# Folding the cross-attention's query and key weights and reading layer-normalised inputs as raw sums in a decoder layer

### What is the reference?

```python
x = layernorm(x + attn(x))                       # z1 -> x1
# cross attention
q = x @ Wq + bq;  k = ctx @ Wk + bk;  v = ctx @ Wv + bv
probs = softmax(q @ k.T / sqrt(256))
x = layernorm(x + probs @ v)                     # z2 -> x2
# routed attention
q, k, v = x @ Wq.T + bq, x @ Wk.T + bk, x @ Wv.T + bv      # heads of 16
q = (q / norm(q) + query_embedding) * softplus(temperature)
h = softmax(q @ k.T / sqrt(16)) @ v
x = layernorm(x + (h * factor(gates(h))) @ Wp.T + bp)
```

### What does the change do?

The weights Wq, Wv (and bv) of the cross attention are centred over the output's or input's width so that a row's mean drops out. Wq and Wk are multiplied into one matrix once (fold), with the biases folded beside it (fold_bias). xq and xk become one product g of the context with the folded matrix, plus one row brow. x1T and x2T transpose the raw sums z1 and z2; the factor rstd (and bias) is applied by VectorE to the products: in cross_scores through shrink and row_bias, in fq, fk and fv by scaled_sum. fk is now computed by row and then transposed (fkT). The residual has its own tile x_again. The orders of all five engines are new; there are still 24 warm_again steps.

```diff
-    elif name == "xk": ... by_column(step, c_t, square["xwk"])
-    elif name == "xq": ... by_column(step, x1_t, square["xwq"])
+    elif name == "fold":                                  # tensor, once
+        pe.wait_ge(centered_done, 1)
+        for a in range(KC):
+            for k in range(KC):
+                ins = nc.tensor.matmul(bank[:, a * C:(a + 1) * C], xwk_t[:, k, a * P:(a + 1) * P],
+                                       xwq_t[:, k, :], start=(k == 0), stop=(k == KC - 1))
+    elif name == "g":
+        by_column(step, c_t, folded)
+    elif name == "brow":
+        for k in range(KC):
+            ins = nc.tensor.matmul(bank[:, 0:N], xbq_wide[:, k, :], c_t[:, k, :],
+                                   start=(k == 0), stop=(k == KC - 1))
     elif name == "x1T":
-        pe.wait_ge(layer_done[0], b + 1)
-        transposed(step, x1)
+        pe.wait_ge(z_done[0], b + 1)
+        transposed(step, x_again)
     elif name == "cross_scores":
-        ... xq_t[:, k, t * P:(t + 1) * P], xk_t[:, k, :]
+        ... x1_t[:, k, t * P:(t + 1) * P], g_t[:, k, :]
     elif name == "x2T":
-        pe.wait_ge(layer_done[1], b + 1)
-        transposed(step, x2_kept[:, b % X2_SLOTS, :, :])
+        pe.wait_ge(z_done[1], b + 1)
+        transposed(step, z[:, 1, :, :])
     elif name == "fk":
-        by_column_split(step, (x2_t_high, x2_t_low), (fw_high[1], fw_low[1]))
+        by_row_split(step, (x2_t_high, x2_t_low), (fw_high[1], fw_low[1]))
+    elif name == "fkT":
+        pe.wait_ge(fk_done, b + 1)
+        transposed(step, fk)
...
+                def scaled_sum(step, dst, bias, done):    # vector: fq, fk, fv
+                    dve.wait_ge(rstd_done[1], step[1] + 1)
+                    dve.wait_ge(*ring.is_ready(*step))
+                    for t in range(T):
+                        ins = nc.vector.scalar_tensor_tensor(dst[:, t, :], both(ring.bank(*step))[:, t, :],
+                                                             rstd[:, 1, t:t + 1], row[bias], ALU.mult, ALU.add)
     elif name == "cross_scores":                          # vector
-        nc.vector.tensor_reduce(cross_stat[:, 0, :], both(ring.bank(*step)), AX.X, ALU.max, negate=True)
+        for t in range(T):
+            ins = nc.vector.tensor_tensor_reduce(
+                out=cross_p[:, t * N:(t + 1) * N], in0=ring.bank(*step)[:, t * N:(t + 1) * N],
+                in1=row_bias[:, t, :], scale=shrink[:, t:t + 1], scalar=3.4e38, op0=ALU.add, op1=ALU.min,
+                accum_out=cross_stat[:, 0, t:t + 1])
...
 ORDER tensor, before (batch 1, from the local attention's end):
-        y:1:6 y:1:7 xv:1:0 xk:1:0 x1T:1:0 m_scores:0:0 m_scores:0:1 xq:1:0
-        m_scores:0:2 m_scores:0:3 m_turn:0:0 cross_scores:1:0 fv:0:0 m_scores:0:4 cross_turn:1:0 m_scores:0:5
-        cross_values:1:0 m_again:0:0 m_again:0:1 m_scores:0:6 m_turn:0:1 m_turn:0:2 m_scores:0:7 m_values:0:0
-        x2T:1:0 warm_again:0:0 m_again:0:2 m_again:0:3 m_turn:0:3 fq:1:0 fk:1:0
+        g:1:0 turn:1:5 y:1:3 fqT:0:0 values:1:4
+        values:1:5 turn:1:6 y:1:4 brow:1:0 values:1:6 m_scores:0:0 m_scores:0:1 turn:1:7 y:1:5 values:1:7
+        m_scores:0:2 y:1:6 y:1:7 fv:0:0 x1T:1:0 m_scores:0:3 m_turn:0:0 cross_scores:1:0 warm_again:0:0 xv:1:0
+        cross_turn:1:0 m_scores:0:4 m_scores:0:5 cross_values:1:0 warm_again:0:1 warm_again:0:2 m_turn:0:1 x2T:1:0
+        m_again:0:0 m_scores:0:6 m_again:0:1 fq:1:0 fk:1:0 m_turn:0:2 m_values:0:0 fkT:1:0
 ORDER sync, the start:
-        load:0:0 xT:0:0 pack:0:0 pack:0:1 load:0:1 pack:0:2 load:0:2 load:0:3 pack:0:3 pack:1:0 pack:1:1 load:0:4
+        pack:0:0 load:0:0 pack:0:1 xT:0:0 pack:0:2 load:0:1 pack:0:3 load:0:2 pack:1:0 pack:1:1 load:0:3 pack:1:2
```

More of the change, by code:

```diff
@@ L90 @@
[L90 to L94, removed]
@@ new lines @@
+        unit:1:4 unit:1:5 y:0:3 values:0:4 values:0:5 scores:1:0 y:0:4 turn:0:6 turn:0:7 unit:1:6 y:0:5 xv:0:0
+        values:0:6 values:0:7 scores:1:1 scores:1:2 fold_bias:0:0 y:0:6 turn:1:0 fold:0:0 y:0:7 unit:1:7 x1T:0:0
+        g:0:0 brow:0:0 unit:1:8 turn:1:1 cross_scores:0:0 scores:1:3 scores:1:4 values:1:0 cross_turn:0:0 unit:1:9
+        unit:1:10 unit:1:11 cross_values:0:0 turn:1:2 y:1:0 x2T:0:0 scores:1:5 values:1:1 values:1:2 turn:1:3 fq:0:0
+        fk:0:0 y:1:1 turn:1:4 fkT:0:0 scores:1:6 scores:1:7 values:1:3 y:1:2 g:1:0 turn:1:5 y:1:3 fqT:0:0 values:1:4
@@ L111 @@
[L111 to L120, removed]
@@ new lines @@
+        unit:1:0 norm:0:4 unit:1:1 values:0:2 norm:0:5 mask:0:6 values:0:3 split_out:0:1 norm:0:6 mask:0:7 unit:1:3
+        center:0:0 unit:1:5 norm:0:7 soft:0:0 values:0:4 mask:1:0 values:0:5 unit:1:6 xv:0:0 mask:1:1 norm:1:0
+        mask:1:2 values:0:6 norm:1:1 fold_bias:0:0 values:0:7 norm:1:2 soft:0:1 z1:0:0 unit:1:7 soft:0:2 rowb:0:0
+        cross_scores:0:0 mask:1:3 split:0:10 norm1:0:0 mask:1:4 unit:1:9 split:0:11 cross_norm:0:0 values:1:0
+        norm:1:3 unit:1:11 split:0:12 z2:0:0 x2T:0:0 mask:1:5 values:1:1 norm:1:4 values:1:2 fq:0:0 norm2:0:0 fk:0:0
@@ new lines @@
+        squares:0:0 newton:0:0 newton:0:1 norm:1:5 mask:1:6 newton:0:2 fkT:0:0 values:1:3 scaled:0:0 norm:1:6
+        mask:1:7 values:1:4 fqT:0:0 norm:1:7 values:1:5 m_max:0:0 values:1:6 m_max:0:1 values:1:7 m_max:0:2 z1:1:0
+        fv:0:0 m_max:0:3 rowb:1:0 cross_scores:1:0 norm1:1:0 cross_norm:1:0 xv:1:0 m_max:0:4 m_max:0:5 z2:1:0
+        x2T:1:0 m_max:0:6 fq:1:0 norm2:1:0 fk:1:0 squares:1:0 newton:1:0 fkT:1:0 newton:1:1 newton:1:2 scaled:1:0
+        m_max:0:7 m_back:0:0 fqT:1:0 fv:1:0 m_back:0:1 m_max:1:0 m_max:1:1 m_back:0:2 m_max:1:2 m_max:1:3 m_back:0:3
@@ L134 @@
[L134 to L138, removed]
+        split:0:0 split:0:1 xT:0:0 split:0:2 split:0:3 split:0:4 split:0:5 split:0:6 split:0:7 unit:0:2 split:0:8
@@ new lines @@
+        split:0:9 unit:0:4 exp:0:0 unit:0:8 exp:0:1 unit:0:10 turn:0:0 exp:0:2 turn:0:1 xT:1:0 exp:0:3 values:0:0
+        values:0:1 exp:0:4 split_out:0:0 turn:0:2 turn:0:3 split_out:0:1 exp:0:5 values:0:2 values:0:3 unit:1:2
+        exp:0:6 exp:0:7 turn:0:4 unit:1:4 turn:0:5 values:0:4 values:0:5 center:0:0 turn:0:6 exp:1:0 turn:0:7
+        values:0:6 values:0:7 soft:0:0 exp:1:1 split:0:10 exp:1:2 turn:1:0 soft:0:1 split:0:11 fold:0:0 brow:0:0
+        g:0:0 x1T:0:0 turn:1:1 unit:1:8 split:0:12 cross_scores:0:0 exp:1:3 values:1:0 unit:1:10 cross_turn:0:0
@@ new lines @@
+        x2T:0:0 turn:1:2 exp:1:4 values:1:1 values:1:2 turn:1:3 exp:1:5 squares:0:0 fkT:0:0 turn:1:4 values:1:3
+        exp:1:6 turn:1:5 g:1:0 fqT:0:0 values:1:4 exp:1:7 turn:1:6 values:1:5 brow:1:0 values:1:6 turn:1:7
+        values:1:7 x1T:1:0 m_turn:0:0 cross_scores:1:0 cross_turn:1:0 m_turn:0:1 x2T:1:0 m_exp:0:0 m_exp:0:1
+        m_turn:0:2 squares:1:0 m_values:0:0 fkT:1:0 m_exp:0:2 m_exp:0:3 m_exp:0:4 m_values:0:1 fqT:1:0 m_turn:0:3
+        m_exp:0:5 m_values:0:2 m_exp:0:6 m_turn:1:0 m_exp:0:7 m_values:0:3 m_exp:1:0 m_turn:1:1 m_exp:1:1 hT:0:0
@@ L169, in banked @@
         return [(name, b, 2 * i), (name, b, 2 * i + 1)]
-    if name in ("x1T", "x2T", "fqT", "hT", "unit", "values", "xk", "xv", "xq", "fq", "fk", "fv",
-                "cross_scores", "cross_turn", "cross_values", "m_turn", "m_values", "m_back", "gate_logits", "ffn"):
+    if name in ("x1T", "x2T", "fqT", "hT", "unit", "values", "xv", "fq", "fk", "fv",
+                "cross_scores", "cross_turn", "cross_values", "fold", "fold_bias", "g", "brow", "fkT", "m_turn", "m_values", "m_back", "gate_logits", "ffn"):
         return [step]
@@ L216, in decoder_layer @@
         cross_ws = sb("cross_ws", P, 3, KC, C)
-        square = {n: cross_ws[:, j, :, :] for j, n in enumerate(("xwq", "xwk", "xwv"))}
+        xwq_t, xwv, xwk_t = (cross_ws[:, j, :, :] for j in range(3))
+        folded = xwk_t
         fw_high, fw_low = ([sb(f"{n}_{part}", P, KC, C, dtype=F32R) for n in ("fwq", "fwk", "fwv")]
@@ L251, in decoder_layer @@
         rstd = sb("rstd", P, 3, T)
-        x1, out_s = z[:, 0, :, :], z[:, 2, :, :]
+        x_again, out_s = z[:, 0, :, :], z[:, 2, :, :]
+        x1 = sb("x1", P, T, C)
+        std = sb("std", P, T)
+        shrink = sb("shrink", P, T)
         x2_kept = sb("x2_kept", P, X2_SLOTS, T, C)
-        xk_t = sb("xk_t", P, KC, N)
+        g_t = sb("g_t", P, KC, N)
+        mean_sums, mean_low = sb("mean_sums", P, 2 * KC + 1), sb("mean_low", P, 2 * KC + 1)
+        xbq_wide = sb("xbq_wide", P, KC, P)
+        bias_fold = sb("bias_fold", P, 2 * KC + 1)
+        row_bias = sb("row_bias", P, T, N)
+        brow = row_bias[:, T - 1, :]
         c_t = sb("c_t", P, KC, N)
         x1_t = sb("x1_t", P, KC, N)
-        xq_t = sb("xq_t", P, KC, N)
+        fk = sb("fk", P, T, C)
         xv = sb("xv", P, T, C)
-        xbq_scaled = sb("xbq_scaled", P, KC)
         cross_stat = sb("cross_stat", P, 3, T)
@@ L540, in _ @@
                             pool.wait_ge(vectors_loaded, 16)
-                        pool.wait_ge(*ring.is_ready("x2T", b, 0))
+                        pool.wait_ge(layer_done[1], b + 1)
```

(130 more changed lines are left out.)

176 lines of the change are left out of this document (84 added, 92 removed).

### What did one profiled run look like?

One profiled execution on the slowest core, in us unless ns is written; L12 is line 12 of the kernel. 1 busy time (PEld: TensorE's weight loads), 2 busy tenths in 40 slices (PEclk: granted clock), 3 DMA queues, 4 the chain that ended last, 5 costly groups with the idle time before them and its releaser, 6 DMA issues.

```text
span 192.0 us, 3907 instructions; the slowest of 8 cores (186.9 to 192.0 us)
## 1 busy us (share of the span) xinstructions
PE 169.2 (88%) x1256; PEld 125.5 (65%) x1256; DVE 129.3 (67%) x397; ACT 100.9 (53%) x289; POOL 67.1 (35%) x108
## 2 busy tenths in 40 slices
PE   7839969499999799999999999889899678798897
PEld 2539856268788678988677989667486344554562
DVE  0349999534978955694588587678948589416572
ACT  4236419909759799024888662223567412666200
POOL 8106367903805666264373690300320100000101
PEclk9999999969999999999999999999999999969999
DMA  5999647993050180043510011334001433000101
GB/s 135 258 292 276 193 98 154 303 331 104 0 109 5 37 129 6 2 87 76 108 59 0 3 32 38 86 81 98 2 4 46 101 89 83 15 3 3 39 15 55
DMA packets 17043, 17.09 MB, mean 89 GB/s; under 512 B 1856, under 2 KB 16256, under 8 KB 17024
## 3 DMA queue, kind: packets, MB, share of 16 engines
q1 hardware_dynamic: 17024, 16.85, 35.0%
HBM read 8.95 MB, written 0.52 MB: 49 GB/s over the span
## 4 chain that ended last, share of the span: by engine, by line
PE 43%; DVE 14%; SPq 13%; DMA 11%; ACT 8%; issue 8%; POOL 3%; ACTq 0%; DVEq 0%
SPq L421 10%; DMA v<-in_w_qkv 4%; PE y_bank L682 4%; PE bank L654 4%; PE bank L666 4%; PE bank L621 4%; DMA qk_t<-qk_rot 4%; PE y_bank L607 4%; POOL qk_rot L515 3%; DVE wqkv_low L1070 3%; PE bank L801 3%; DVE rope_sin L1131 2%; PE bank L565 2%; PE bank L736 2%; PE bank L593 2%
## 5 line engine op out<-in xcount | busy, mean ns | idle before, releaser
L523 POOL TENSOR_SCALAR probs<-probs,row_inv 128x128 f32<-128x128 f32 x64 | 26.4, 432 | 27.4 <-DVE row_inv L1152 27.4
L887 ACT ACTIVATE probs<-scores,neg_max 128x128 f32<-128x128 f32 x64 | 28.3, 450 | 6.6 <-DVE neg_max L1143 6.1
L515 POOL TENSOR_TENSOR qk_rot<-qk_rot,rope_sin 128x512 f32<-128x512 f32 x16 | 21.7, 1367 | 22.8 <-DVE rope_sin L1131 22.8
L1143 DVE CUSTOM_DVE_ANT_0 scores<-bank,mask_s 128x128 f32<-128x128 f32 x64 | 19.4, 352 | 9.7 <-ACT probs L887 6.2
L1161 DVE TENSOR_REDUCE m_max<-bank 128x2 f32<-128x512 f32 x32 | 20.0, 683 | 5.0 <-PE bank L769 5.0
L989 ACT ACTIVATE m_probs<-bank 128x512 f32<-128x512 f32 x32 | 16.6, 602 | 8.4 <-PE bank L801 4.4
L607 PE MATMUL y_bank<-warm_tile 128*128 128x512 bf16 x64 | 17.6, 417 | 1.3 <-POOL warm_tile L500 1.3
L494 POOL TENSOR_SCALAR var_eps<-moments 128x2 f32<-128x2 f32 x6 | 1.3, 222 | 44.5 <-DVE moments L1028 44.5
L621 PE MATMUL bank<-x_t_high,wqkv_high 128*128 128x256 f32 x64 | 13.5, 292 | 3.2 <-DVE rope_sin L1131 2.5
L899 ACT ACTIVATE probs_t<-bank 128x384 f32<-128x384 f32 x32 | 13.6, 488 | 4.9 <-PE bank L654 4.9
L654 PE MATMUL bank<-ident,probs 128*128 128x128 f32 x96 | 14.8, 286 | 0.7 <-POOL probs L523 0.5
(11 more groups left out here) (192 smaller groups left out, 386.1 us busy)
## 6 DMA issues: line engine op xcount, KB each, us to landing
qk_t<-qk_rot SPq DMA_DIRECT2D x32, 128.0 KB, 2.4
wqkv_high<-wqkv_low SPq DMA_DIRECT2D x24, 64.0 KB, 2.1
v<-in_w_qkv SPq DMA_DIRECT2D x2, 512.0 KB, 9.2
m_probs<-in_w_out SPq DMA_DIRECT2D x1, 1024.0 KB, 9.0
cross_ws<-in_cross_w SPq DMA_DIRECT2D x1, 768.0 KB, 8.3
x_kept<-in_routed_w SPq DMA_DIRECT2D x1, 768.0 KB, 10.4
fk_parts<-wqkv_low SPq DMA_DIRECT2D x12, 64.0 KB, 2.1
fq_parts<-wqkv_low SPq DMA_DIRECT2D x12, 64.0 KB, 2.1
```

Source lines behind the costliest of these rows:

```text
L515: nc.gpsimd.tensor_tensor(tile, tile, rope_sin[n % 2][:, :], ALU.add).then_inc(rot_done, 1)
L523: ins = nc.gpsimd.tensor_scalar(tile, tile, row_inv[:, n % STAT_SLOTS, t:t + 1], 1.0, ALU.mult, ALU.mult)
L887: ins = nc.scalar.activation(probs[:, n % P_SLOTS, lo:hi], scores[:, n % S_SLOTS, lo:hi], ACT.Exp, bias=neg_max[:, at, t:t + 1], scale=-1. ...
L1143: ins = nc.vector.tensor_tensor_reduce(out=scores[:, n % S_SLOTS, lo:hi], in0=ring.bank("scores", b, h)[:, lo:hi], in1=mask_s[:, lo:hi], s ...
```

### How long did it take before?

| what | value |
|---|---|
| time, median of 3 runs | 196.06 us (195.24 to 196.89) |
| span of the profiled execution, slowest core | 192.0 us (cores: 186.9 to 192.0) |
| TensorE busy | 169.2 us (88%), 1256 products |
| VectorE busy | 129.3 us (67%), 397 instructions |
| ScalarE busy | 100.9 us (53%), 289 instructions |
| GpSimd busy | 67.1 us (35%), 108 instructions |
| chain that ended last | TensorE 43%, VectorE 14%, SyncE issuing 13%, DMA 11%, ScalarE 8%, issue 8%, GpSimd 3% |
| SyncE issuing stacks (line 421), of that chain | 10% |

### What was expected?

The prediction took batch 1's chain, z1 to the fk copies (26.9 us), to bound the kernel after a full TensorE stretch. Chain loss about 7.3 us, less 2 to 3 us delay, net about 5: 190.5 us, range 184.5 to 196.0.

### Did it help?

New time over old: 0.969, so faster.

| | before | after |
|---|---|---|
| time, median | 196.11 us (195.24 to 196.89) | 189.75 us (188.63 to 191.08) |
| ratio, 95% interval | | 0.969 (0.964 to 0.974) |
| span of the profiled execution, slowest core | 192.0 us | 187.9 us (its own time: 189.72 us) |
| TensorE busy | 169.2 us, 1256 products | 168.4 us, 1284 products |
| VectorE, ScalarE, GpSimd busy | 129.3, 100.9, 67.1 us | 130.7, 103.2, 68.9 us |

A forecast was written before the change was run, and what follows sets the result against it.

The forecast's parts named there:

- The chain of batch 1 sets the time: After batch 1's local attention, z1 through cross attention to the fk copies, 26.9 us, sets the time; TensorE idles behind it.
- Norm1, xq and norm2 leave the chain: Batch 1, z1 to the fk copies: 3.5 us, 2.6 (product and two copies) and 3.1 come off, together 9.2.
- fkT, fk's scaling and a two-part row maximum enter it: Added between batch 1's z1 and fk copies: transposes 0.66 us, scaled sum 0.89, maximum some 0.3; together 1.9.
- fold, g, brow and fkT delay z1 of batch 1: New TensorE work before y:1:7, partly replacing batch 0's xk and xq, makes batch 1's z1 2 to 3 us later.
- The later loads return a little at the start: At the kernel's start, SyncE's new order with later loads may save a little time; nothing was counted for it.
- Net about 5 us: Whole kernel: the chain's loss of about 7.3 us, less 2 to 3 us of z1 delay in batch 1.
- The strongest way to the other side: Work moved ahead of y:1:7 delays batch 1's z1 by 5 us or more: about 199 us; slower by over 1%: 0.14.
- the full stretch: The time while batch 1's local attention runs, with TensorE full: 19.65 of 20 us busy from 70 to 90 us.

### Why the prediction came out, and where its sum was off

The main cause of the 6 us: batch 1's chain, from the residual sum z1 to the copies of fk that release the stacking DMAs, took 27.1 us before (mean of the eight cores) and takes 19.2 with the change, and the end of the kernel follows it: from those copies to the end it is 45.7 us before and 45.4 after. Ahead of that chain two causes act against each other: the new steps and orders delay its start by 7.9 us, and packs (SyncE's copies that the local attention's scores read) issued ahead of the bulk loads bring it forward by 4.0.

- *The chain of batch 1 sets the time.* Shown. With a product and copies of xq's size put back between x1T and cross_scores of batch 1 alone, the chain grew by 3.0 us and the time by 1.8%, 3.4 us. With only batch 1's two transposes made to wait for the norms again, the chain grew by 9.3 us and the kernel became slower than before the change, at a ratio of 1.015 (1.003 to 1.027).
- *Norm1, xq and norm2 leave the chain, 9.2 us; fkT, fk's scaling and a two-part row maximum enter it, 1.9; net 7.3.* Measured on the profiled cores: 3.0, 3.7 and 3.0 us leave, 2.0 enter, net 7.7. xq was taken too low by 1.1, as other products of TensorE also stood between it and cross_scores, one group of them behind a wait of 0.94 us for a DMA.
- *fold, g, brow and fkT delay z1 of batch 1 by 2 to 3 us.* The first mis-sized term. With the loads of before put back at the head of SyncE's order, z1 of batch 1 came at 124.9 us, where it came at 117.0 before the change: 7.9 us of delay, 2.6 of it ahead of batch 0's z1 and 5.3 between the two. In the second stretch TensorE's busy time went from 38.7 to 43.8 us on the profiled cores, and it waited for 2.3 us in place of 0.6, 1.6 of them for a pack. The prediction counted the new products, but not the steps of batch 0's routed attention and of batch 1's local attention that the orders moved into this stretch. It also left the fold's bias products without a price: 20 products with a single column each took 2.4 us, where the fold took 1.9. Not all of the 2.6 us is work, though: with the loads first, TensorE waited 4.3 to 5.6 us for packs up to 80 us on three cores, where it waited 2.3 to 2.8 before the change.
- *The later loads return a little at the start; count nothing.* The second mis-sized term, of the other sign. That new head of SyncE's order is worth 4.0 us: with the old one back, the kernel took 194.4 us, a ratio of 0.990 (0.981 to 0.998) in place of 0.969. With the old head TensorE waited 4.7 us on the profiled core for the third pack, which took 6.8 us to land among the loads, and then ran at the lower clock; with the new one the scores that read it start 3.3 us earlier and wait for nothing. The kernel with the old products in the new orders points the same way: there batch 0's z1 came 3.2 us earlier than before the change (74.2 us for 77.4).
- *Net about 5 us, 190.5 us.* The prediction's own terms give 4.3 to 5.3 us, so 190.8 to 191.8 us, and its 190.5 lies a little beyond them. Measured: 7.9 - 7.9 + 4.0 + 0.3 behind the chain = 4.3 us, which is what the mean span of the cores lost (189.8 to 185.5). The time lost about 6. In the timed runs whose cores are on record, the slowest core lay 3.6 us over the mean of the cores before (16 runs) and 2.3 after (four runs), so some 1.3 us come from cores lying closer together. What draws them together was not tried and stays open.
- *The strongest way to the other side: the full stretch swallows everything, 199 us.* Half of it happened: without the earlier packs the delay of z1 exceeds 5 us, and the change is worth 1%. It did not win because the chain's 7.9 us reached the end in full.

So the chain was sized well, 7.3 us for 7.9, but the total was right by two misses that offset each other: about 5 us too little delay, and 4 us of earlier packs left out. That they nearly cancel is luck.

Neither the new orders without the algebra nor the algebra without the new orders brought a gain, in the one mixture tried of each. The old products run in the new orders took 215.2 us, with TensorE waiting 13 us for norms at four transposes. The new algebra in the old orders was slower than the kernel before by about 20 us on the die with a mean clock of 0.96 to 0.97 (spans of 207.0 to 210.8 us, where it was 186.9 to 191.8); its x1T stood behind three products although its input was ready, but on the core taken apart 14 of 17 us were lost ahead of the chain. How much of either loss is the placing of the steps and not the mixture was not separated.

One thing that the sum could not see: putting the norms back cost 9.3 us on the chain, though the prediction had taken only 6.6 off for them. TensorE had nothing to do for 3.2 us before each transpose, and ran at the lower clock for some time behind each (0.50 on average from 125 to 130 us on one core, 0.66 from 140 to 145). With unread products in both places the chain grew by only 6.4 us, close to the prediction's 6.6, but the kernel was no faster for it (ratio 1.013, 1.009 to 1.018).

### What carries over to other kernels?

Cut the span at landmarks that every version has (here z1 of each batch and the last copy ahead of the stacking DMAs), and compare stretch by stretch on every core: a gain of 8 us on the chain and a delay of 8 us ahead of it look like nothing in sums of busy time. When an algebraic change lets a step start earlier, the step must also stand earlier in the engine's order; here the order that suited the new dependences was a bad one for the old. Price what a change of order moves ahead of the critical step as carefully as the step itself, DMA issues included.

### What did the runs show of the hardware?

- A wait on the chain cost more than its length: 3.2 us of idle TensorE, and then a granted clock of 0.50 (1.2 GHz) for about 5 us, in which cross_scores took 3.72 us in place of 1.97.
- Filling both waits with products that nothing reads kept the clock at 1.00 there and shortened the chain by 2.9 us, but the time was the same within its interval: four of the eight cores took 47.6 to 50.5 us from there to the end, in place of 45.4 to 46.1, one of them at 0.50 from 168 to 174 us.
- Twenty products with a single column took 2.4 us at full clock in the changed kernel, 16 of them 1.95 us, as long as eight products of the same depth with 256 columns (1.89).
- A copy of 128 KB between two tiles of the SBUF took 6.8 us to land while bulk loads kept the DMA engines 99% busy; the median of such copies in the changed kernel is 2.6 us.
